# Convolution stage: the products by q laid out by term instead of by output channel

### What does this kernel compute?

```python
B, HD, L = k.shape                       # 8, 256, 512
H = HD // head_dim                       # head_dim 8, H = 32
kv = jnp.einsum('bhil,bhjl->bijhl', k_, v_)
y = irfft(rfft(kv, n=2 * L) * rfft(ssm_kernel, n=2 * L))[..., :L]
out = y + kv * D[None, None, None, :, None]
out = jnp.einsum('bijhl,bhil->bjhl', out, q_)
```

### What was edited?

The order of terms and channels in prod.

In `prod` the two inner axes change places. Before, the eight terms of an output channel j lay side by side (`[row, j, term]`), term i holding the product with q_i; now the eight channels of a term lie side by side (`[row, term, j]`), and the terms are ordered by kind: slot 0 the squares, slot 1 the single pairs, slots 2 and 3 the pairs within a quad, slots 4 to 7 the pairs across quads. Squares are stored as a run of eight (before: 36 bytes apart), single pairs within a run of eight, swapped two by two. The reduction of VectorE reads the terms of a channel with a stride of eight elements; GpSimd's adds read and write runs of eight channels. The number of instructions and of elements in each stays.

```diff
--- before.py
+++ after.py
@@ -815,8 +815,8 @@
         kv = [sb(f"kv{i}", [P, LB * B, PAIRN]) for i in range(2)]
         toep = [sb(f"toep{i}", [P, L]) for i in range(2)]
         POOL_SUMS = 10
-        half = sb("half", [P, POOL_SUMS, I, I // 2])
-        quarter = sb("quarter", [P, POOL_SUMS, I, I // 4])
+        half = sb("half", [P, POOL_SUMS, I // 2, I])
+        quarter = sb("quarter", [P, POOL_SUMS, I // 4, I])
         stats2 = sb("stats2", [P, NT, 6])
         mv2 = sb("mv2", [P, NT, 2])
         ve2 = sb("ve2", [P, NT])
@@ -930,12 +930,12 @@
                     pool.wait_ge(ym_done, h + 1)
                     if not first:
                         pool.wait_ge(yp_done, h)
-                    nc.gpsimd.tensor_tensor(half[:], mine[:, :, :, 0:I // 2], mine[:, :, :, I // 2:I], ALU.add).then_inc(half_ready, 1)
+                    nc.gpsimd.tensor_tensor(half[:], mine[:, :, 0:I // 2, :], mine[:, :, I // 2:I, :], ALU.add).then_inc(half_ready, 1)
                     pool.wait_ge(half_ready, h + 1)
-                    nc.gpsimd.tensor_tensor(quarter[:], half[:, :, :, 0:I // 4], half[:, :, :, I // 4:I // 2], ALU.add).then_inc(quarter_ready, 1)
+                    nc.gpsimd.tensor_tensor(quarter[:], half[:, :, 0:I // 4, :], half[:, :, I // 4:I // 2, :], ALU.add).then_inc(quarter_ready, 1)
                     pool.wait_ge(quarter_ready, h + 1)
                     nc.gpsimd.tensor_tensor(yT[:].rearrange("p k b c -> p (k b) c")[:, LB * B - POOL_SUMS:LB * B, ds(I * h, I)],
-                                            quarter[:, :, :, 0], quarter[:, :, :, 1], ALU.add).then_inc(yp_done, 1)
+                                            quarter[:, :, 0, :], quarter[:, :, 1, :], ALU.add).then_inc(yp_done, 1)
 
                 products(0, 0, True)
                 products(1, 1, True)
@@ -1007,32 +1007,31 @@
                     q = qT[:].rearrange("p k b c -> p (k b) c")[:, :, ds(I * h, I)]
                     y = psum[:, 4 * e:4 * e + LB, :].rearrange("p k (b n) -> p (k b) n", n=YROW)
                     quad = y[:, :, QUAD:TWO].rearrange("p a (j i) -> p a j i", i=I2)
-                    by_j = quad.rearrange("p a j i -> p a i j")
+                    by_i = quad.rearrange("p a j i -> p a i j")
 
                     def over(part, n):
-                        return part.unsqueeze(2).to_broadcast([P, LB * B, n, n])
+                        return part.unsqueeze(3).to_broadcast([P, LB * B, n, n])
 
                     mult = nc.vector.tensor_tensor
-                    mult(o[:, :, I2:I, 0:I2], quad, over(q[:, :, 0:I2], I2), ALU.mult)
-                    mult(o[:, :, 0:I2, I2:I], by_j, over(q[:, :, I2:I], I2), ALU.mult)
+                    mult(o[:, :, I2:I, I2:I], by_i, over(q[:, :, 0:I2], I2), ALU.mult)
+                    mult(o[:, :, I2:I, 0:I2], quad, over(q[:, :, I2:I], I2), ALU.mult)
                     for g in range(2):
                         at, lo_at, hi_at = TWO + I4 * I4 * g, I2 * g, I2 * g + I4
                         two = y[:, :, at:at + I4 * I4].rearrange("p a (j i) -> p a j i", i=I4)
-                        mult(o[:, :, hi_at:hi_at + I4, lo_at:hi_at], two, over(q[:, :, lo_at:hi_at], I4), ALU.mult)
-                        mult(o[:, :, lo_at:hi_at, hi_at:hi_at + I4], two.rearrange("p a j i -> p a i j"),
-                             over(q[:, :, hi_at:hi_at + I4], I4), ALU.mult)
-
-                    flat = o.rearrange("p a j i -> p a (j i)")
+                        mult(o[:, :, I4:I2, hi_at:hi_at + I4], two.rearrange("p a j i -> p a i j"),
+                             over(q[:, :, lo_at:hi_at], I4), ALU.mult)
+                        mult(o[:, :, I4:I2, lo_at:hi_at], two, over(q[:, :, hi_at:hi_at + I4], I4), ALU.mult)
+
                     one = y[:, :, ONE:DIAG].unsqueeze(3).to_broadcast([P, LB * B, I2, 2])
-                    here = bass.AP(prod[e], I, [[LB * B * I * I, P], [I * I, LB * B], [2 * (I + 1), I2], [1 - I, 2]])
-                    mult(here, one, q.rearrange("p a (g t) -> p a g t", t=2), ALU.mult)
-                    ins = mult(flat[:, :, 0::I + 1], y[:, :, DIAG:PAIRN], q, ALU.mult)
+                    swapped = bass.AP(prod[e], I + 1, [[LB * B * I * I, P], [I * I, LB * B], [2, I2], [-1, 2]])
+                    mult(swapped, one, q.rearrange("p a (g t) -> p a g t", t=2), ALU.mult)
+                    ins = mult(o[:, :, 0, :], y[:, :, DIAG:PAIRN], q, ALU.mult)
                     ins.then_inc(ym_done, 1)
 
                 def sum_over_i(h, e):
                     dve.wait_ge(ym_done, h + 1)
                     nc.vector.tensor_reduce(yT[:].rearrange("p k b c -> p (k b) c")[:, 0:LB * B - POOL_SUMS, ds(I * h, I)],
-                                            prod[e][:, 0:LB * B - POOL_SUMS], X, ALU.add)\
+                                            prod[e][:, 0:LB * B - POOL_SUMS].rearrange("p a s j -> p a j s"), X, ALU.add)\
                        .then_inc(y_done, 1)
 
                 scale_by_q(0, 0, True)
```

### What did one profiled run look like?

One profiled execution on the slowest core, in us unless ns is written; L12 is line 12 of the kernel. 1 busy time (PEld: TensorE's weight loads), 2 busy tenths in 40 slices (PEclk: granted clock), 3 DMA queues, 4 the chain that ended last, 5 costly groups with the idle time before them and its releaser, 6 DMA issues.

```text
span 1217.9 us, 20490 instructions
## 1 busy us (share of the span) xinstructions
PE 1020.0 (84%) x7064; PEld 886.0 (73%) x7080; DVE 781.0 (64%) x1638; ACT 486.0 (40%) x774; POOL 264.9 (22%) x409
## 2 busy tenths in 40 slices
PE   1589878888885999995199998999999999999910
PEld 1367766766664777774199997999999999999810
DVE  6647567767655699999533347346666666666476
ACT  1446356545652100000522232235555655565312
POOL 1311011101131577772000000710000000000264
PEclk9879689989997999998599999899999999999965
DMA  7442994214400112212220001745777777777356
GB/s 278 87 88 59 355 291 96 50 39 86 87 2 17 36 57 55 52 52 80 68 90 36 34 36 44 293 163 188 237 235 233 237 245 233 234 237 227 110 165 197
DMA packets 99825, 164.68 MB, mean 135 GB/s; under 512 B 7224, under 2 KB 54456, under 8 KB 99776
## 3 DMA queue, kind: packets, MB, share of 16 engines
q1 hardware_dynamic: 94656, 147.25, 40.2%
q0 software_dynamic: 5120, 16.78, 4.2%
HBM read 97.73 MB, written 36.78 MB: 110 GB/s over the span
## 4 chain that ended last, share of the span: by engine, by line
PE 43%; DVE 3%; issue 2%; ACT 1%; DMA 1%; POOL 0%; DVEq 0%; ACTq 0%; POOLq 0%
PE psum L1727 27%; PE psum L1745 13%; PE psum L1700 3%; PE psum L1677 1%; DVE got L1621 0%; DVE stats L1632 0%; PE psum L1685 0%; DMA got<-yg,slot_i 0%; DVE fin L1628 0%; ACT xs L1475 0%; POOL got L1406 0%; ACT xh L1439 0%; DMA xrow<-xs 0%; DVE xl L1574 0%; DVE before_t L1540 0%
## 5 line engine op out<-in xcount | busy, mean ns | idle before, releaser
L1108 PE MATMUL psum<-kv,toep 128*128 128x288 f32 x640 | 155.4, 406 | 0.8 <-ACT cT L964 0.8
L1108 PEld LDWEIGHTS psum<-kv,toep 128*128 128x128 f32 x640 | 121.5, 190 | 34.5 <-ACT cT L964 1.0
L1727 PE MATMUL psum<-xh,wh_g 128*128 128x256 f32 (+1 forms) x468 | 136.3, 291 | 10.4 <-DVE wl_u L1567 5.7
L1727 PE MATMUL psum<-xl,wh_u 128*128 128x256 f32 (+1 forms) x468 | 132.8, 284 | 0.0
L1727 PE MATMUL psum<-xl,wh_g 128*128 128x256 f32 (+1 forms) x468 | 132.5, 283 | 0.0
L1727 PE MATMUL psum<-xh,wh_u 128*128 128x256 f32 (+1 forms) x468 | 132.4, 283 | 0.0
L1727 PE MATMUL psum<-xh,wl_u 128*128 128x256 f32 (+1 forms) x468 | 132.3, 283 | 0.0
L1727 PE MATMUL psum<-xh,wl_g 128*128 128x256 f32 (+1 forms) x468 | 132.1, 282 | 0.0
L1406 POOL DMA_INDIRECT got<-yg,slot_i x32 | 34.5, 1079 | 364.7 <-DMA yg<-yout 348.3
L1586 DVE TENSOR_TENSOR hr<-sil,psum 128x256 f32<-128x256 f32 (+1 forms) x117 | 48.7, 416 | 90.5 <-ACT sil L1445 90.4
L1445 ACT ACTIVATE sil<-psum 128x256 f32<-128x256 f32 (+1 forms) x117 | 44.1, 377 | 150.9 <-PE psum L1727 149.2
(11 more groups left out here) (242 smaller groups left out, 2450.4 us busy)
## 6 DMA issues: line engine op xcount, KB each, us to landing
stg_g<-in_wg SPq DMA_DIRECT2D x23, 704.0 KB, 4.5
stg_u<-in_wu SPq DMA_DIRECT2D x23, 704.0 KB, 4.4
xg<-zero SPq DMA_DIRECT2D x1, 11776.0 KB, 34.7
stg_d<-in_wd SPq DMA_DIRECT2D x23, 512.0 KB, 4.1
xrow<-xg SPq DMA_DIRECT2D x23, 512.0 KB, 5.3
yg<-yout SPq DMA_DIRECT2D x23, 512.0 KB, 4.9
toep<-krow SPq DMA_DIRECT2D x32, 256.0 KB, 3.1
xrow<-xs SPq DMA_DIRECT2D x16, 512.0 KB, 3.1
```

The source lines that it names most:

```text
L1108: ins = mm(psum[:, 4 * e + lb, :].rearrange("p (b n) -> p b n", n=YROW)[:, :, 0:PAIRN], toep[e][:, d], kv[e][:, mb * B:(mb + 1) * B, :], s ...
L1727: ins = mm(psum[0:w, f, i * J:(i + 1) * J], ww[j.wp][i][:, k, f0:f0 + w], xx[j.e][:, k, :], start=(k == 0 and ww is wh and xx is xh), stop ...
```

### How fast was the old version?

| | before |
|---|---|
| time, median of 3 (lowest to highest) | 1233.56 us (1231.92 to 1240.04) |
| the profiled execution: its time, span | 1219.68 us, 1217.9 us |
| busy over the span: TensorE, VectorE, ScalarE, GpSimd | 1020.0, 781.0, 486.0, 264.9 us |
| TensorE's convolution matmuls (L1108) | 155.4 us, 640 records |
| VectorE: pairs of quads (L1016, L1017) | 22.1 + 21.8 us, 32 each |
| VectorE: pairs within a quad (L1021, L1022) | 18.0 + 17.9 us, 64 each |
| VectorE: single pairs (L1028), squares (L1029) | 20.6 + 20.3 us, 32 each |
| VectorE: sum over the terms (L1034) | 47.6 us for 30 of 32 |
| GpSimd: sum over the terms (L933, L935, L937) | 27.6 + 14.5 + 8.9 us |

### What was predicted before the run?

TensorE bounded the loop at 4.73 us a head; a slowed strided sum would make VectorE the pace at 5.02 to 5.67 us, adding 9 to 29 us to 1233 us. Likeliest nearer two steps: 1256 us, range 1230 to 1268.

### Did it help?

The edit cost 1.8% of the run time.

| | before | after |
|---|---|---|
| time, median (lowest to highest) | 1232.74 us (1227.04 to 1240.04) | 1257.18 us (1247.08 to 1259.15) |
| the profiled execution: its time, span | 1219.68, 1217.9 us | 1255.99, 1254.2 us |
| convolution stage in the profile, from TensorE's first `cin` transpose to its first `yT` transpose | 179.4 us | 201.3 us |

The ratio after to before is 1.0178, with a 95% interval of 1.0101 to 1.0256: slower by some 24 us.

What follows compares the result with a forecast made beforehand.

Steps and rivals of the forecast that it cites:

- TensorE sets the pace of the loop before: Convolution loop of 32 heads: TensorE busy 40.00 of 40 us, VectorE 37.50; one head takes 4.73 us.
- Squares and single pairs stored in runs give back 0.30 us per head on VectorE: VectorE's products: 256 elements stored in runs take 0.33 us; TensorE hides the gain, alone moving the end under 1 us.
- The sum's strided read is dearer, by 0.82 to 1.47 us per sum: VectorE's sum of 1408 elements, terms 32 bytes apart: slowed read held likeliest, nearer to two steps; chance of slower 0.53.
- The lower bound: VectorE's sum priced like scattered stores, 1.63 ns an element instead of 1.05: grows 0.82 us, 9 us over 31 heads.
- the upper one: VectorE's sum if every strided read takes two steps: grows 1.47 us, a head takes 5.67 us, 29 us added.
- a free read: Rival at VectorE's sum: strided read free, TensorE still sets 4.73 us, time stays 1233 us; nearly as likely, 0.45 within 1%.
- VectorE's chain after the change: VectorE's steps per head, start to start: 4.50 - 0.30 + 0.82 = 5.02 us, or 5.67 us with two-step reads.
- the predicted 0.29 to 0.94: Loss per head in the loop: VectorE's 5.02 us (0.29 over TensorE) to 5.67 us, against TensorE's 4.73 us.

### Why was the prediction right: time, cause and the hidden gain, with two sizes off?

The main cause of the measured outcome is VectorE's sum over the terms. It reads its eight terms 32 bytes apart since the change, and takes 2.70 us instead of 1.58 for a head. With that VectorE needs longer for a head than TensorE and sets the pace: 5.51 us a head instead of 4.85. The kernel took 1257.18 us, against 1232.74 before. With only this read put back to adjacent elements (which then adds eight channels instead of eight terms) it took 1229.08 us, and with only this read made strided in the kernel before 1259.62 us, where the kernel before, measured alongside these two, took 1235.89 us.

- **TensorE sets the pace of the loop before.** Right. Before, its matmuls waited 0.8 us in the whole loop, and VectorE waited for it, 15.9 us in all. With the sum put back and the shorter stores kept, VectorE had 0.30 us less to do per head and a head still took 4.86 us against 4.85 before.
- **Squares and single pairs stored in runs give back 0.30 us per head on VectorE, and TensorE hides that.** Right. Start to start the two products went from 0.48 to 0.33 us each. The hidden gain showed only where VectorE set the pace: with the strided sum in place a head took 5.77 us with the old stores and 5.51 us with the new ones, 0.26 us less.
- **The sum's strided read is dearer, by 0.82 to 1.47 us per sum.** Right, and near the middle: 2.70 - 1.58 = 1.12 us. The lower bound was a guess from slow stores at 28 and 36 bytes, the upper one supposed a second step for every element; no row showed such a read, and a free read was held nearly as likely. The runs showed what decides: with its elements 8 bytes apart the sum took 1605 ns, with 16 bytes 2674. That the forecast time, 1256 us, came within 2 us of the measured one is luck: it was chosen between sums that added 9 and 29 us.
- **The two sizes that were off.** The pace before was read from one head, 4.73 us; the heads alternate between 4.73 and 4.97 us, as first products at 498.48, 503.45 and 508.18 us show, so the mean is 4.85. And VectorE's chain after the change was added up from start to start, as if the next head's products could follow the sum at once. They overwrite the `prod` buffer that this sum has just read, so they wait for its end: after the change the sum ran from 504.73 to 507.43 and the next product started at 507.57. By steps alone a head would be 2.66 + 2.62 = 5.28 us (two sums that follow each other directly end 5.24 us after the first began, 2.62 each); measured were 5.51, the mean from 419.8 to 590.6 us over 31 heads. The first error made the loss too big by 0.12 us a head, the second too small by some 0.2, so they cancelled in good part: the measured loss of 0.66 us a head lies inside the predicted 0.29 to 0.94.
- **The sum of it.** 31 x (5.51 - 4.85) = 20.4 us, and at the end of the loop, where nothing hides the last two sums, 1.84 us more from the last head's first product to TensorE's first transpose of the result (6.11 to 7.95 us). The start of the stage was 0.3 us shorter, so the convolution stage as a whole grew by 22.0 us. The medians grew by 24.4; the other 2.4 lie within the spread of single executions.

What stays open: with only the sum's read put back the kernel took some 6 us less than the kernel before, measured alongside (ratio 0.9918 to 0.9984). Its convolution stage was only 1.2 us shorter, and the loop's pace was the same. TensorE's granted clock averaged 0.910 over these executions, against 0.907 for the kernel before; that this is the rest is not shown.

### What carries over to other kernels?

When stores are gathered into runs, see who reads them next: here 512 elements per head were stored in runs and 1408 were then read with a stride, and the reader paid 1.12 us for the writer's 0.30. Before that, ask whose time the change shortens: an engine that waits for another in every round has nothing to give back, but a small lengthening soon makes it the pace. And a chain of instructions that reuse a buffer is priced from end to start where one must wait for the other's end, and over several rounds of the loop, not one.

### What did the runs show of the hardware that was not expected?

- VectorE's reduction of 1408 fp32 elements from SBUF, eight at a time, took 1605 ns at a stride of 4 and of 8 bytes in the new layout (1585 in the kernel before, at 4), 2674 at 16 and 2704 at 32: a step between 8 and 16 bytes, of about 1.7 times, and next to nothing more from 16 to 32.
- The same stride of 16 bytes read from PSUM cost VectorE's products nothing: before, a product of 512 elements that reads `psum` with a stride of four fp32 took 681 ns, its twin with adjacent ones 691. After the change the two stand in the other order, and the strided one took 692 ns, the adjacent one 681: the 10 ns go with the first place in a head, not with the stride.
- GpSimd's second and third add grew a little though they read longer runs since the change: 452 to 527 ns for 160 elements, 318 to 353 for 80; the first, of 320, kept 863. This goes with the layout of their own operands and not with VectorE's sum beside them: with only the sum put back they took 527 and 351 ns, with only the sum made strided 452 and 318. Why is open. In the changed kernel nothing in the loop waited for them; with the sum put back VectorE's products did in 14 heads, 10.4 us in all, while TensorE did not stand still.
